# Full attention: value matmuls of two score units back to back, with four slots of probabilities

**Trace summary.** The page is one execution under the profiler, slowest core; times in us unless marked ns, Lnnn a source line. Parts: engine busy times, 40 slices in busy tenths (PEclk is TensorE's granted clock), DMA queues, the critical chain, the costliest instruction groups (busy, mean ns, idle before and its releaser), DMA issues. The chain is left out here.

```text
span 736.4 us, 11928 instructions; the slowest of 8 cores (722.7 to 736.4 us)
## 1 busy us (share of the span) xinstructions
PE 570.0 (77%) x4506; PEld 351.4 (48%) x4506; DVE 434.4 (59%) x1302; ACT 300.2 (41%) x542; POOL 159.1 (22%) x229
## 2 busy tenths in 40 slices
PE   2796443992099999999999999788891467899695
PEld 1474311450045555555556555465650244666473
DVE  3565272992078787887856674255451668583660
ACT  1342200451046666666667657432331023344341
POOL 2564400000000012112131055523453000000132
PEclk9899665997589999999999999889996569899898
DMA  3389996999960002600000000000057989000001
GB/s 97 106 120 114 91 111 105 129 117 111 121 83 2 1 2 63 166 3 1 1 3 1 2 3 3 1 1 0 9 112 111 135 103 124 2 4 4 2 13 53
DMA packets 41432, 41.04 MB, mean 56 GB/s; under 512 B 11563, under 2 KB 36975, under 8 KB 41375
## 3 DMA queue, kind: packets, MB, share of 16 engines
q1 hardware_dynamic: 41375, 40.27, 38.1%
HBM read 29.40 MB, written 10.57 MB: 54 GB/s over the span
## 5 line engine op out<-in xcount | busy, mean ns | idle before, releaser
L946 DVE TENSOR_REDUCE full_maxes<-full_pM 116x1 f32<-116x444 f32 (+12 forms) x421 | 221.6, 568 | 107.9 <-PE full_pM L825 66.7
L936 ACT ACTIVATE full_probs<-full_pS 116x696 f32<-116x696 f32 (+4 forms) x320 | 186.0, 628 | 173.3 <-PE full_pS L864 152.0
L822 PE MATMUL full_pM<-full_k_local,full_q_local 117*116 117x401 bf16 (+10 forms) x352 | 119.1, 350 | 1.8 <-DVE full_maxes L946 1.4
L880 PE MATMUL full_pO<-full_probs,v_far 116*32 116x348 f32 (+4 forms) x1280 | 108.4, 411 | 0.2
L864 PE MATMUL full_pS<-full_q_local,full_k_local 120*116 120x348 bf16 (+4 forms) x512 | 104.7, 282 | 2.4 <-ACT full_probs L936 1.7
L822 PEld LDWEIGHTS full_pM<-full_k_local,full_q_local 117*116 117x116 bf16 x352 | 44.4, 130 | 64.8 <-DVE full_maxes L946 56.1
L864 PEld LDWEIGHTS full_pS<-full_q_local,full_k_local 120*116 120x116 bf16 (+1 forms) x512 | 59.2, 132 | 21.4 <-ACT full_probs L936 10.8
L1326 DVE CUSTOM_DVE_ANT_0 band_masked<-band_pM,mask_q 128x256 bf16<-128x256 f32 (+1 forms) x138 | 49.0, 405 | 23.0 <-issue 22.1
L1315 ACT ACTIVATE band_probs<-band_pS 128x1024 f32<-128x1024 f32 (+2 forms) x40 | 37.5, 941 | 52.0 <-PE band_pS L1252 51.5
L864 PE MATMUL full_pS<-q_extra,k_extra 120*111 120x232 bf16 (+1 forms) x128 | 27.8, 300 | 37.2 <-DMA q_extra<-full_max_parts 37.2
L1211 PE MATMUL band_pM<-band_k_op,band_q_op 96*128 96x256 bf16 (+1 forms) x138 | 29.0, 308 | 23.5 <-DMA band_k_op<-k_parts 23.5
(11 more groups left out here) (194 smaller groups left out, 862.0 us busy)
## 6 DMA issues: line engine op xcount, KB each, us to landing
full_k_local<-k_parts SPq DMA_DIRECT2D x6, 601.5 KB
full_q_local<-q_parts SPq DMA_DIRECT2D x12, 217.5 KB
band_q_op<-q_parts SPq DMA_DIRECT2D x18, 145.0 KB, 9.6
band_k_op<-k_parts SPq DMA_DIRECT2D x18, 145.0 KB, 10.2
q_parts<-proj_a_parts SPq DMA_DIRECT2D x6, 261.0 KB, 17.9
q_parts<-proj_b_parts SPq DMA_DIRECT2D x4, 348.0 KB, 7.9
k_parts<-proj_b_parts SPq DMA_DIRECT2D x4, 348.0 KB, 11.3
k_parts<-proj_a_parts SPq DMA_DIRECT2D x4, 333.0 KB, 9.3
```

The lines of the kernel that those rows point to most:

```text
L822: mm = pe.matmul(bank[0:QW, 0:p.width], queries(s, h, p.tile * QW, QW, rows), keys(h, p.key, p.width, rows), start=True, stop=not p.diagonal)
L880: mm = pe.matmul(pO[VW * h:VW * (h + 1), unit.lo:unit.width], v_sb[0:rows, unit.tile, g * HG + h], probs[0:rows, u % 2, h, unit.lo:unit.wi ...
L936: act.activation(probs[0:rows, u % 2, 2 * pair:2 * pair + 2, unit.lo:unit.width], pS[0:rows, pair, :, unit.lo:unit.width], ACT.Exp).then_i ...
L946: dve.reduce_max(maxes[:, p.turn, p.head * SEG_TILES + p.tile, p.part:p.part + 1], bank[0:QW, 0:p.width], AX.X).then_inc(ring_read, 1)
```

**Old kernel.**

| what | before |
|---|---|
| time, median of 3 runs | 731.35 us (726.69 to 733.1) |
| the profiled execution: span of its slowest core | 736.4 us |
| PE busy | 570.0 us (77%) |
| DVE busy | 434.4 us (59%) |
| ACT busy | 300.2 us (41%) |
| value matmuls (L880), busy | 108.4 us, 1280 instructions, mean 411 ns |
| score matmuls (L864) of local keys, busy | 104.7 us |
| piece matmuls (L822) of local keys, busy | 119.1 us |
| row maxima (L946) on DVE, busy | 221.6 us, mean 568 ns |
| exponentials (L936) on ACT, busy | 186.0 us, mean 628 ns |

**Task.**

```python
x = x + attn_a(layernorm(x), Wq, Wk, Wv, Wo)      # the layer that is touched
x = x + ffn(layernorm(x), ...)
x = x + attn_b(layernorm(x), ...)                 # banded
x = x + ffn(layernorm(x), ...)

def attn_a(x, Wq, Wk, Wv, Wo):
    q, k, v = (x @ Wq.T), (x @ Wk.T), (x @ Wv.T)  # split in heads
    scores = einsum('bhqd,bhkd->bhqk', q, k) / sqrt(D)
    bias = -dist[None] * slopes[:, None, None]    # -inf above the diagonal
    attn = softmax(scores + bias[None], axis=-1)
    return heads_together(einsum('bhqk,bhkd->bhqd', attn, v)) @ Wo.T
```

**Modification.** The values of two neighbouring units of a chunk are issued together, behind the scores of the unit after them; a chunk of odd length ends with a single one. `probs` has four slots where it had two. The projection's buffers are cut from 512 columns to the widest chunk.

```diff
--- before.py
+++ after.py
@@ -161,9 +161,10 @@
     rstd = sb("rstd", [P, 2, NJ])
     xn = sb("xn", [P, 2, NJ, C])
     xnT = sb("xnT", [P, CH, n_rows])
-    full = sb("full", [P, 4, BANK])
-    rest = sb("rest", [P, 4, BANK])
-    parts = sb("parts", [P, slots, 3, BANK], BF16)
+    columns = max(size(ch) for ch in chunks)
+    full = sb("full", [P, 4, columns])
+    rest = sb("rest", [P, 4, columns])
+    parts = sb("parts", [P, slots, 3, columns], BF16)
     pT = psum("pT", [P, CH, BANK])
     pQK = psum("pQK", [P, 4, BANK])
     pV = psum("pV", [P, 2, 2, C])
@@ -462,6 +463,22 @@
 MAX_STEPS = 7
 
 
+PROB_SLOTS = 4
+
+
+def batches():
+
+    out = []
+    for i, end in enumerate(CHUNK_ENDS):
+        first = CHUNK_ENDS[i - 1] + 1 if i else 0
+        for u in range(first, end + 1, 2):
+            out.append(list(range(u, min(u + 2, end + 1))))
+    return out
+
+
+BATCHES = {batch[-1]: batch for batch in batches()}
+
+
 Piece = namedtuple("Piece", "turn head tile key width part diagonal")
 
 
@@ -574,7 +591,7 @@
 
         ROWS = HG * SEG_TILES
         widest = max(tiles for _, tiles in Q_CHUNKS) * QW
-        probs = sb("probs", [P, 2, HG, widest])
+        probs = sb("probs", [P, PROB_SLOTS, HG, widest])
         mask_q = sb("mask_q", [P, P], BF16)
         mask_k = sb("mask_k", [P, P], BF16)
         maxes = sb("maxes", [QW, len(TURNS), ROWS, MAX_PARTS])
@@ -878,7 +895,7 @@
                     wait_past(pe, o_copied, sum(end < u for end in CHUNK_ENDS))
                 for h in range(HG):
                     mm = pe.matmul(pO[VW * h:VW * (h + 1), unit.lo:unit.width], v_sb[0:rows, unit.tile, g * HG + h],
-                                   probs[0:rows, u % 2, h, unit.lo:unit.width], start=unit.first, stop=unit.last)
+                                   probs[0:rows, u % PROB_SLOTS, h, unit.lo:unit.width], start=unit.first, stop=unit.last)
                 mm.then_inc(p_used, 1)
 
             wait_loaded(EXTRA, True)
@@ -904,8 +921,8 @@
                     scores(at, 1)
                     for use in pieces[cuts[0]:cuts[1]]:
                         use_ring(use)
-                if 1 <= at <= len(UNITS):
-                    values(at - 1)
+                for u in BATCHES.get(at - 1, []):
+                    values(u)
                 for use in uses[cuts[1] if at < len(UNITS) else 0:]:
                     use_ring(use)
 
@@ -930,10 +947,10 @@
                     act.wait_ge(beyond_done, m + 1)
                     act.activation(weights[:, m], beyond[:], ACT.Exp).then_inc(weights_done, 1)
 
-                wait_past(act, p_used, u - 1)
+                wait_past(act, p_used, u - PROB_SLOTS + 1)
                 for pair in range(2):
                     act.wait_ge(s_ready, 2 * u + pair + 1)
-                    act.activation(probs[0:rows, u % 2, 2 * pair:2 * pair + 2, unit.lo:unit.width],
+                    act.activation(probs[0:rows, u % PROB_SLOTS, 2 * pair:2 * pair + 2, unit.lo:unit.width],
                                    pS[0:rows, pair, :, unit.lo:unit.width], ACT.Exp).then_inc(p_ready, 1)
                 if u - 1 in CHUNK_ENDS:
                     copy_sums(u - 1)
```

**Outcome.** Run time went up by 0.8%.

The changed kernel takes 735.43 us (median of 13 runs, 732.55 to 760.61) against 731.35 us before (median of 13 runs). The ratio is 1.008, 95% interval 1.005 to 1.011: slower by a little under 1%. The forecast was 721 us, with a range of 712 to 731. One run of each kernel, of 760.61 and 768.46 us, was far slower than the rest (in that of the changed kernel four cores had a granted clock of 0.81 to 0.82), and the ratio leaves both out.

What follows compares the result with a forecast made beforehand. Full attention was taken as bound by TensorE. Of 76 pairs of units 57 counted, each saving 0.18 us on average, 10 us in all against the 731.35 us before: forecast 721 us, range 712 to 731.

Steps and rivals of the forecast that it cites:

- What a switch costs: Full attention, into and out of the narrow value matmuls: 150 ns more behind, 90 ns ahead, about 0.24 us together.
- How many pairs count: Of full attention's 76 pairs of units, 57 remain after some 7 and 12 drop out: 13.7 us at most.
- the wait for the local keys: Loads leaving TensorE empty from 180 to 200 us; claimed to swallow some 7 pairs.
- the last turns: Last four turns of full attention, 12 pairs: no maxima left, exponentials set the pace, so not counted.
- what the two other engines give back: Four-maxima units: VectorE idles about 0.2 us, so 0.16 us a pair comes through; average 0.18, total 10 us.
- The other side: Values hold TensorE 1.3 us; VectorE and ScalarE run dry by 0.3 us a pair: 735 us; no separate chance.
- The slots: Four slots of probabilities: claimed to take away no wait that shows in the rows; no saving counted.

**Why the forecast was wrong.**

The forecast was 721 us, 10 us faster, with a range of 712 to 731. The kernel took 735.4 us where it had taken 731.4 (ratio 1.008, 1.005 to 1.011).

**The main cause.** With two units' values issued together, TensorE serves neither ScalarE nor VectorE for up to 1.3 us, and both run dry. Afterwards it does two units of scores and pieces (the matmuls of which VectorE takes the row maxima) without values in between, faster than these engines can free the PSUM banks, and it waits: 16.2 us more ahead of scores, whose banks ScalarE frees, and 7.2 us more ahead of the ring of three banks, which VectorE frees. That is 23.4 us of new gaps against 17.7 us saved on switches between the wide form of scores and pieces and the narrow form of the values. The attention stage behind the loads, from the copy of the fourth value sums to the last, grew from 262.4 to 267.4 us, on all cores.

The two engines were tested by giving them less to do. With the exponentials cut to half in both kernels, the same change made the stage shorter by 5.1 us (258.1 to 253.0), and the gaps ahead of scores grew by 4.7 us instead of 16.2. With the maxima cut to half as well, it made the stage shorter by 11.9 us (254.3 to 242.4), and the gaps ahead of the ring grew by 0.6 us instead of 7.2. Some 5 us of growth ahead of scores stayed in both tests; its cause is open.

**What a switch costs: right.** The forecast put 0.24 us on each change into the narrow form of the values and out of it. With exponentials and maxima halved, a pair of wide units (348 columns) took 4.14 us with its values together and 4.40 with them apart: 0.26. Over the 68 pairs behind the loads the switches gave 17.7 us, again 0.26 a pair. In the kernel before, about 0.15 us of it lies behind the values and 0.09 ahead of them. It hardly matters what follows: from a group of 232 columns, which need 0.39 us, it is 0.53 us to the start of scores and 0.54 to that of a piece. The Trainium skill, TensorEngine Tiling (Array Packing), Key Properties, says that changing the tiling mode drains TensorE; these gaps at each change of form agree with it.

**How many pairs count: too low, and harmless.** The forecast gave seven pairs to the wait for the local keys, and the stretch behind it leaves out eight. It counted twelve pairs of the last turns as worth nothing, in the belief that ScalarE sets their pace. Over their 28 units the changed kernel took 46.5 us instead of 47.0. With half the exponentials the kernel before took 44.4 us for them, so ScalarE does hold TensorE up there, but only in part.

**The step that failed: what the two other engines give back.** The forecast let 0.16 to 0.18 us of each pair's 0.24 come through, because VectorE would idle for about 0.2 us a pair where a unit has four maxima. VectorE idled for 0.67 us in such a pair: only two of the four pieces of a step stand ahead of the values, which began at 362.39 us with about 1.06 us of maxima left in the ring; VectorE ran out at 363.45 and got work at 364.12. With 4.0 us of maxima in a pair, that idle time makes the 4.62 us that the pair took, 0.22 more than before and not 0.16 less. And for the pairs that it counted the sum had no term for ScalarE at all, as ScalarE was idle for 0.81 us of a wide unit's 2.20. That share says nothing of the step without values: in narrow chunks (232 columns) TensorE started the next unit's scores in the same banks 1.07 us after the last ones (386.38 to 387.45), and 0.37 us of that was waiting; in the kernel before, values lay in between each time. This term was the larger one: 16.2 of the 23.4 us.

The Trainium skill, Perfetto Trace Analysis, Matmuls, has independent groups rotate through different PSUM banks, so that the evacuation of one overlaps the next group. Here each head pair comes back to its own two banks at every unit, and the gaps ahead of scores grew from 11.7 to 27.9 us. No run here gave the scores more banks.

**The other side was described and held to be unlikely.** The forecast named engines that run dry by 0.3 us a pair, and 735 us. The gaps grew by 0.34 us a pair (23.4 / 68), more than the switch saved, and the time was 735.4 us. So the mechanism was seen and its size judged wrong. The chances were 0.05 for slower by over 1%, 0.28 for within 1%, where the measured 0.8% falls, and 0.67 for faster by over 1%.

**The slots: right.** That the four slots take no wait away was forecast. With them and the smaller buffers alone, and each unit's values issued singly, the ratio was 0.998 (0.993 to 1.003).

**What to carry to other kernels.**

Work that is gathered into longer blocks on the busiest engine saves its switches, but takes from its neighbours the steady supply. Before counting the saving, lay the new order out for one period with each neighbour's buffers: how long it can work from what is buffered when the block begins, and how soon after it the busiest engine wants a bank again. Where a neighbour's work fills most of the period and its buffers hold only one or two units of it, the idle time that the block gives it comes back as a wait; more slots can help only at the buffer that limits. Here TensorE waited for banks of PSUM, and four slots of probabilities instead of two changed nothing by themselves.

**What the runs showed of the hardware.**

- The price of a switch between full-width bf16 matmuls and 32-column f32 matmuls in four groups is about 0.25 us for a round trip, and none of it shows as idle: PE was busy for 79.27 of 80 us before (320 to 400 us) while the time from start to start exceeds the columns by 59.7 us in 262.4 us of the stage, 36.6 of it at switches. Starts, and not busy shares, measured it.
- The values of a second unit right behind the first cost just their columns: 1.31 us for two against 0.73 for one, 0.58 us more, which is 4 x 348 columns at 2.4 GHz (granted clock 1.00). The eight weight loads of the second unit are hidden.
- The same stage, timed from one event on the core to another behind the loads, agreed over eight cores within 1.0 us before and 0.4 us after, while their whole spans differed by 14 to 17 us.
